# Rows of ones on ScalarE, one row of maxima through SyncE, output projections in pairs, and the last row sums ahead of the last P.V visit

### Which function is being tuned?

```python
xn = layernorm(x)                              # 1024 x 256
q, k, v = split(xn @ W_in.T + b_in)            # 16 heads of 64
q, k = rope(q), rope(k)
att = softmax(causal(q @ k.T / 8))             # per head, 1024 x 1024
att_out = concat_heads(att @ v) @ W_out.T + b_out
r = sigmoid((mu_r * xn + (1 - mu_r) * prev) @ W_r.T)
kk = relu((mu_k * xn + (1 - mu_k) * prev) @ W_k.T) ** 2
out = x + att_out + r * (kk @ W_v.T)           # prev: xn moved down by one row
```

### What does the change do?

- The two rows of ones in `k2` are written by ScalarE as an activation that copies a broadcast one, the first ahead of the layernorm, the second behind the first transposes; GpSimd's memsets go.
- GpSimd's `wlo` of unit 0 waits until VectorE has written the first half of `xn`.
- ScalarE's rounding of unit 0's first half (`hi`) is ahead of its first copy of the values.
- The DMAs of unit 6's far row of maxima are issued by SyncE.
- In slots 2 to 5 the second projection of the unit before comes right behind the first, and the third and fourth together behind the visit at step 6.
- At the end the row sums come ahead of the P.V visit, the division ahead of projection 1, and the last projection and store are done in two halves.

```diff
+PAIRED = range(2, NP - 2)
...
-        at[2, "b"] += out_project(1, prev)
-        at[5, "a"] += out_project(2, prev)
-        at[7, "a"] += out_project(3, prev)
+        if u in PAIRED:
+            at[1, "b"] += out_project(1, prev)
+        else:
+            at[2, "b"] += out_project(1, prev)
+            at[5, "a"] += out_project(2, prev)
+            at[7, "a"] += out_project(3, prev)
...
     at[6, "b"] += visit(u, 3, 4, 5) + acc(u, 5, 6)
+    if u in PAIRED:
+        at[6, "b"] += out_project(2, prev) + out_project(3, prev)
...
-    ev = [("xload", dict(q=q)) for q in range(4)] + [("first_loads", {})]
+    ev = [("xload", dict(q=q)) for q in range(4)] + [("first_loads", {}), ("row_of_ones", dict(k=0))]
...
-    ev += [("stats", dict(q=2)), ("stats", dict(q=3)), ("whi", dict(u=0)), ("wlo", dict(u=0)), ("row_of_ones", {}), ("warm", dict(k=18))]
-    ev += [("xt", dict(half=0, c=c)) for c in range(CK)]
+    ev += [("stats", dict(q=2)), ("stats", dict(q=3)), ("whi", dict(u=0)), ("wlo", dict(u=0)), ("warm", dict(k=18))]
+    ev += [("xt", dict(half=0, c=c)) for c in range(CK)] + [("row_of_ones", dict(k=1))]
...
-    ev += values(0, 0) + hi(0, 0) + [("wload", dict(u=2)), ("wvload", dict(u=2)), ("near_operands", {})] + values(1, 0) + lo(0, 0)
+    ev += hi(0, 0) + values(0, 0) + [("wload", dict(u=2)), ("wvload", dict(u=2)), ("near_operands", {})] + values(1, 0) + lo(0, 0)
...
 def ending():
     u = NP - 1
-    return visit(u, 9, 10, 11) + [("last_sum", {})] + out_project(1, u) + [("store", dict(k=1))] + [("last_norm", dict(q=q)) for q in range(2)] + \
-        [e for k in (2, 3) for e in out_project(k, u) + [("store", dict(k=k))]]
+    ev = [("last_sum", {})] + visit(u, 9, 10, 11) + [("last_norm", dict(q=q)) for q in range(2)] + out_project(1, u) + [("store", dict(k=1))]
+    ev += out_project(2, u) + [("store", dict(k=2))]
+    for t in (NT - 2, NT - 1):
+        ev += [("last_oproj", dict(k=t)), ("last_store", dict(k=t))]
+    return ev
...
-    return (e.u, e.far) == (0, 0) or e.u == NP - 1
+    return (e.u, e.far) in ((0, 0), (NP - 2, 1)) or e.u == NP - 1
...
                 pe.wait_ge(S["acc_done"], added_through(u, done_by[-1]))
+                pe.wait_ge(S["exp_done"], len(TILES) * NP)
+                pe.wait_ge(S["mask_done"], len(DIAGONAL) * NP)
...
+            def do_last_oproj(e):
+
+                g = job(e)
+                pe.wait_ge(S["piece_ready"], 2)
+                done(e, mm(g[:, 0:D], y_sb[:, P * e.k:P * e.k + P], wo_sb[:, NP - 1, :], start=True, stop=True))
...
+            def do_row_of_ones(e):
+                act.wait_ge(consts, N_CONSTS)
+                A(k2[e.k][KD:KD + 1, :, :], ones[KD:KD + 1, 0:1].rearrange("p (h t) -> p h t", h=1).broadcast_to([1, 2, T]), ACT.Copy)\
+                    .then_inc(S["row_of_ones"], 1)
...
+            def do_last_oproj(e):
+                g = take(e)
+                dve.wait_ge(S["ff_added"], e.before("ff_added"))
+                dve.wait_ge(S["o_added"], 4 * (NP - 1))
+                tt(out_acc[:, e.k, :], g[:, 0:D], out_acc[:, e.k, :], ALU.add).then_inc(S["o_added"], 1)
...
-            def do_row_of_ones(e):
-                pool.wait_ge(S["w_lo_ready"], e.before("w_lo_ready"))
-                for i in range(2):
-                    nc.gpsimd.memset(k2[i][KD:KD + 1, :, :].bitcast(F32), 1.0).then_inc(S["row_of_ones"], 1)
-                pool.wait_ge(S["row_of_ones"], 2)
...
                 pool.wait_ge(S["w_hi_ready"], e.u + 1)
+                if e.u == 0:
+
+                    pool.wait_ge(S["xn_ready"], 1)
...
+            def do_last_store(e):
+                sp.wait_ge(S["o_added"], e.before("o_added"))
+                dma(out_v[:, e.k:e.k + 1, :], out_acc[:, e.k:e.k + 1, :]).then_inc(S["stored"], 16)
```

More of the change, by code:

```diff
@@ L269 @@
 LO_DMAS = 4
-RING_KINDS = ("xt", "proj", "vproj", "sum", "last_sum", "oproj", "max", "mt", "bo", "ffk", "ffr", "ffv")
+RING_KINDS = ("xt", "proj", "vproj", "sum", "last_sum", "oproj", "last_oproj", "max", "mt", "bo", "ffk", "ffr", "ffv")
 def by_scalar(f):
@@ L311, in signals @@
         "oproj": dict(o_added=1),
+        "last_oproj": dict(o_added=1),
         "store": dict(stored=16),
+        "last_store": dict(stored=16),
         "max": dict(max_done=1),
@@ L319, in signals @@
         "xsum": dict(xT_ready=1),
-        "row_of_ones": dict(row_of_ones=2),
+        "row_of_ones": dict(row_of_ones=1),
         "xt": dict(x_hi_ready=1, x_lo_ready=1),
@@ L360, in numbered @@
                 each = 2 if kind == "ffr" else 1
-                by = {"xt": "x_lo_ready", "vproj": "v_ready", "sum": "ln_sum", "last_sum": "piece_ln", "oproj": "o_added", "max": "max_done",
+                by = {"xt": "x_lo_ready", "vproj": "v_ready", "sum": "ln_sum", "last_sum": "piece_ln", "oproj": "o_added", "last_oproj": "o_added", "max": "max_done",
                       "mt": "mrow_copied", "bo": "bo_ready", "ffk": "relu_ready", "ffr": "sig_split", "ffv": "ff_gated"}[kind]
@@ L723, in _ @@
             run(pe, dict(warm=do_warm, bo=do_bo, xt=do_xt, proj=do_proj, vproj=do_vproj, max=do_max, mt=do_mt, qk=do_qk, pv=do_pv,
-                         sum=do_sum, last_sum=do_last_sum, oproj=do_oproj, ffk=do_ffk, ffr=do_ffr, ffv=do_ffv))
+                         sum=do_sum, last_sum=do_last_sum, oproj=do_oproj, last_oproj=do_last_oproj, ffk=do_ffk, ffr=do_ffr, ffv=do_ffv))
         @block.scalar
@@ L903, in do_ffg @@
                 A(gate, gate, ACT.Exp).then_inc(S["sig_ready"], 1)
-            run(act, dict(wvhi=do_wvhi, sum=do_sum, last_sum=do_last_sum, ln=do_ln, xt=do_xt, whi=do_whi, rope=do_rope, hi=do_hi, near_operands=do_near_operands,
+            run(act, dict(row_of_ones=do_row_of_ones, wvhi=do_wvhi, sum=do_sum, last_sum=do_last_sum, ln=do_ln, xt=do_xt, whi=do_whi, rope=do_rope, hi=do_hi, near_operands=do_near_operands,
                           far_rounded=do_far_rounded, far_rest=do_far_rest, vproj=do_vproj, spread=do_spread, qk=do_qk, mt=do_mt, ffs=do_ffs, ffk=do_ffk, ffe=do_ffe, ffl=do_ffl, ffg=do_ffg))
@@ L1067, in _ @@
             run(dve, dict(bo=do_bo, stats=do_stats, ln=do_ln, xt=do_xt, wlo=do_wlo, rope=do_rope, radd=do_radd, lo=do_lo, norm=do_norm, last_norm=do_last_norm,
-                          oproj=do_oproj, max=do_max, join=do_join, ffx=do_ffx, ffr=do_ffr, ffd=do_ffd, ffv=do_ffv))
+                          oproj=do_oproj, last_oproj=do_last_oproj, max=do_max, join=do_join, ffx=do_ffx, ffr=do_ffr, ffd=do_ffd, ffv=do_ffv))
         @block.gpsimd
@@ L1176, in do_ffk @@
                 tt(relu, relu, relu, ALU.mult).then_inc(S["act_ready"], 1)
-            run(pool, dict(row_of_ones=do_row_of_ones, lo=do_lo, ln=do_ln, wlo=do_wlo, wvlo=do_wvlo, radd=do_radd, qk=do_qk, acc=do_acc, xb=do_xb, xsum=do_xsum, ffk=do_ffk))
+            run(pool, dict(lo=do_lo, ln=do_ln, wlo=do_wlo, wvlo=do_wvlo, radd=do_radd, qk=do_qk, acc=do_acc, xb=do_xb, xsum=do_xsum, ffk=do_ffk))
         @block.sync
@@ L1273, in do_store @@
                 dma(out_v[:, rows, :], out_acc[:, rows, :]).then_inc(S["stored"], 16)
+            def do_last_store(e):
+                sp.wait_ge(S["o_added"], e.before("o_added"))
+                dma(out_v[:, e.k:e.k + 1, :], out_acc[:, e.k:e.k + 1, :]).then_inc(S["stored"], 16)
             run(sp, dict(xload=do_xload, first_loads=do_first_loads, near_operands=do_near_operands, near_rest=do_near_rest,
                          far_operands=do_far_operands, operands=do_operands, operands_rest=do_operands_rest, wload=do_wload, wvload=do_wvload, mt=do_mt, ffw=do_ffw,
-                         store=do_store))
-            sp.wait_ge(S["stored"], 16 * 4)
+                         store=do_store, last_store=do_last_store))
+            sp.wait_ge(S["stored"], 16 * 5)
 def kernel(L0_attn_x, L0_attn_W_in, L0_attn_b_in, L0_attn_W_out, L0_attn_b_out, L0_ffn_W_r, L0_ffn_W_k, L0_ffn_W_v,
```

### What does the profiler show before the change?

How to read it: one execution, slowest core, us unless ns; L and a number is a source line. 1 busy time by engine, 2 the same in 40 slices (tenths; PEclk the granted TensorE clock), 3 DMA queues, 4 the chain that set the end, 5 groups by cost and what they waited for, 6 DMA issues and landing times. The chain is left out here.

```text
span 363.1 us, 6081 instructions; the slowest of 8 cores (359.2 to 363.4 us)
## 1 busy us (share of the span) xinstructions
PE 344.3 (95%) x1721; PEld 233.3 (64%) x1723; DVE 245.5 (68%) x539; ACT 164.8 (45%) x331; POOL 271.2 (75%) x356
## 2 busy tenths in 40 slices
PE   8688899999999999999999999999998999999995
PEld 3475578746755676757675768576765665676653
DVE  3786684588657747884698568848767469664743
ACT  1342632553445335542656163615364374636441
POOL 1748887779877977796779857985699758693670
PEclk9899999999999999999999999999999999999999
DMA  6896488004940492029600960096028700000002
GB/s 140 239 208 155 116 173 193 16 0 93 218 98 0 115 216 52 0 51 220 136 4 14 223 141 0 1 211 139 2 87 194 157 1 2 1 0 2 0 29 88
DMA packets 18672, 33.89 MB, mean 93 GB/s; under 512 B 4048, under 2 KB 11216, under 8 KB 18640
## 3 DMA queue, kind: packets, MB, share of 16 engines
q1 hardware_dynamic: 17632, 32.28, 38.8%
q10 hardware_dynamic: 1008, 1.23, 1.4%
HBM read 7.22 MB, written 1.05 MB: 23 GB/s over the span
## 5 line engine op out<-in xcount | busy, mean ns | idle before, releaser
L1160 POOL TENSOR_TENSOR acc_sb<-acc_sb,p_sb 128x512 f32<-128x512 f32 (+3 forms) x154 | 154.6, 1034 | 24.1 <-PE y_ps L662 24.1
L863 ACT ACTIVATE p_sb<-st_ps 128x512 f32<-128x512 f32 (+3 forms) x160 | 73.2, 468 | 85.2 <-PE st_ps L649 71.7
L648 PE MATMUL st_ps<-q,k 128*128 128x512 f32 (+1 forms) x192 | 74.9, 391 | 1.8 <-ACT p_sb L863 1.4
L1024 DVE CUSTOM_DVE_ANT_0 masked<-g_ps,mask_b 128x256 bf16<-128x256 f32 (+3 forms) x128 | 61.1, 499 | 13.7 <-PE g_ps L627 13.2
L627 PE MATMUL g_ps<-k,q 128*128 128x384 f32 (+3 forms) x192 | 63.4, 376 | 4.2 <-DMA k<-parts 1.9
L649 PE MATMUL st_ps<-q,k 65*128 65x512 f32 (+1 forms) x192 | 67.0, 349 | 0.0
L662 PE MATMUL y_ps<-p_sb,v 128*64 128x512 f32 (+3 forms) x320 | 58.1, 471 | 1.3 <-POOL p_sb L1147 1.3
L1028 DVE TENSOR_REDUCE far_low<-g_ps 128x1 f32<-128x384 f32 (+1 forms) x64 | 41.7, 652 | 23.4 <-PE g_ps L627 23.4
L627 PEld LDWEIGHTS g_ps<-k,q 128*128 128x128 f32 (+1 forms) x192 | 35.4, 189 | 28.8 <-issue 14.5
L662 PEld LDWEIGHTS y_ps<-p_sb,v 128*64 128x64 f32 x320 | 22.1, 136 | 37.2 <-issue 29.3
L1010 DVE TENSOR_TENSOR out_acc<-g_ps,out_acc 128x512 f32<-128x512 f32 x32 | 22.0, 689 | 34.6 <-PE g_ps L694 34.4
(11 more groups left out here) (113 smaller groups left out, 520.7 us busy)
## 6 DMA issues: line engine op xcount, KB each, us to landing
k<-parts SPq DMA_DIRECT2D x84, 128.0 KB, 4.0
q<-parts SPq DMA_DIRECT2D x28, 256.0 KB, 4.1
q<-parts SPq DMA_DIRECT2D x32, 128.0 KB, 3.9
w_raw<-wqk SPq DMA_DIRECT2D x7, 256.0 KB, 4.1
out_acc<-x SPq DMA_DIRECT2D x4, 256.0 KB, 5.5
wv_raw<-wv SPq DMA_DIRECT2D x4, 256.0 KB, 5.2
wo_sb<-wo SPq DMA_DIRECT2D x1, 1024.0 KB, 7.5
k<-parts SPq DMA_DIRECT2D x16, 64.0 KB, 2.5
```

Source lines behind the costliest of these rows:

```text
L648: mm(st, k1[s][:, h, P * j:P * j + P], q_sb[s][:, 0, h, q], start=True, stop=False)
L863: A(probs(e.n), st_ps[e.n % 2][:, c0:HALF], ACT.Exp, scale=SCALE).then_inc(S["exp_done"], 1)
L1024: ins = nc.vector.tensor_tensor_reduce(out=masked[:, e.before("max_done") % 2, 0:width], in0=g[:, 0:width], in1=mask_b[:, HALF - width:HAL ...
L1160: tt(a, a, probs(e.n), ALU.add).then_inc(S["acc_done"], 1)
```

### What were the times without the change?

| what | value |
|---|---|
| time of the profiled execution | 365.93 us |
| its span, slowest core | 363.4 us (cores 359.2 to 363.4) |
| granted clock of the cores | 0.982 to 0.995 |
| PE, DVE, ACT, POOL busy | 95%, 68%, 45%, 75% |
| warm-up matmuls, 15 in a row | from 2.42 us for 4.22 us |
| last P.V visit of the last unit starts | 351.42 us |
| last row sums: first matmul, first Ln on them | 352.76 us, 355.13 us |
| last addition to out_acc | 359.35 us for 0.69 us |
| longest waits of PE's matmuls, 80 to 345 us | st_ps <- ACT p_sb 1.4 us in 3; g_ps <- DVE far_low 1.0 us in 3 |

### What was predicted before the run?

TensorE, busy 95% of the span, was taken as the bound, with the chain of waits setting the time at both ends. Gains of 1.9 (beginning), 1.6 (pairs), 1.5 (end) and 0.2 (SyncE row) made 5.2 us: 360.8 us, range 359.0 to 363.2.

### Did it help?

New time over old: 1.0113, so slower.

The changed kernel takes 370.05 us (median of 6 runs, 367.81 to 371.94) against 365.66 us before (6 runs, 365.14 to 366.44): ratio 1.0113, 95% interval 1.0084 to 1.0143. It is slower by about 4 us; I had forecast 360.8 us. The spans of the cores in its profiled execution are 363.8 to 369.1 us, and were 359.2 to 363.4 us.

The account below looks back on a forecast made before the run.

Parts of the forecast that it names:

- The saving of 2.3 us by pairs: Units 2 to 5: pairing projections avoids a 0.19 us cost of leaving plain float32 at 12 places, 2.3 us.
- the term of 1.6 us: Net gain counted for the paired projections: 2.3 us saved, some of it returned by fuller ring banks and VectorE's additions.
- 0.7 us in all for fuller banks and additions: Part of the pairs' saving that fuller ring banks and VectorE's additions were expected to give back.
- The beginning: First half's layernorm: with GpSimd quiet, four tiles take 1.5 us instead of 3.94; 1.9 us counted after possible delays.
- The end: Last unit: sums' Ln and Exp run under P.V, division starts earlier, last addition is half as long; 1.5 us counted.
- The row through SyncE: Steady part: issuing the row from SyncE frees about 1.4 us of ScalarE's issuing; 0.2 us gain counted.
- The way to the other side: Pairs fill the ring, TensorE waits 0.6 us at each of eight pairs, DMAs swallow the beginning's gain: 367 us; slower 0.02.

### Why was the prediction wrong?

The main cause of the measured loss is the pairs of output projections in units 2 to 5. Added alone to the kernel before they make it slower by 0.90% (0.60 to 1.21), about 3.3 us; with all of the change but the pairs the kernel is at 0.9951 of before (0.9902 to 1.0). In the profiles the stretch that holds them goes from 131.0 us to 134.6 us.

- **The saving of 2.3 us by pairs doesn't exist.** I read the 0.47 us of the first matmul behind a lone projection, against 0.28 for the next, as a price of leaving plain float32 that a pair pays once: 12 places, 0.19 us each. It is the last part of the projection's own work: a lone projection holds TensorE for 0.86 us, two for 1.72, and a pair for 1.74. The code has two matmuls of 256 columns in each projection (not four, as the description of the kernel has it), and the trace two records for each of these, so four records of 0.215 us. The Trainium skill (FP8 and Floating Point Precision, TensorE Precision Notes) says that true FP32 takes 4 passes through the array; an estimate from that page, with one column a cycle, is 2 x 4 x 256 columns at 2.4 GHz, 0.85 us. The trace agrees with 0.86, and leaves nothing for a switch. This was the step that failed: the term of 1.6 us that I counted as a gain was a loss of about 3.3 us.
- **Moving work on a full engine took it away from ahead of waits.** In the kernel before TensorE was busy for 18.40 of 18.40 us in the half of unit 4 in which a pair would later stand, with DMAs and VectorE only just ready. By the landings in the trace of the kernel before, unit 4's far row was there 0.4 to 0.6 us ahead of the scores that read it, and the last operands of unit 3's second head 0.1 to 0.4 us ahead of the maxima on seven of eight cores; matmuls that do wait start 0.24 and 0.14 us behind these landings, so 0.2 to 0.4 us were free in the one place, and 0 to 0.2 us in the other. In unit 5 it was 0 to 1.0 us. The second projection had stood between the transpose of the far row and the scores that need the row; put ahead of the transpose, it starts the row's DMA that much later, and the scores wait 0.3 to 0.9 us in unit 4 on all cores, and 0.15 us in unit 2 on three. With only the first and second projections paired the stretch was 0.8 us longer. The third had stood ahead of the second head's maxima; without it these come up 0.86 us sooner, ahead of their operand DMAs, and wait 0.1 to 0.5 us in unit 3 on six cores and 0.7 to 1.0 us in unit 5 on five. (On two of the six the profile names VectorE as what ended the wait; on core 0 the last operands landed 0.13 us ahead of the start, and the bank had been free for 1.6 us.) The Trainium skill (DMA: Bandwidth & Descriptors, Rules for kernel authors) advises to issue a DMA early, compute, and wait late; the trace shows the reverse move and its price.
- **VectorE was no slack engine where it counted.** I allowed 0.7 us in all for fuller banks and additions. It is busy 68% on the average, but without a break from the end of the third P.V visit of a unit to the multiplication that frees the bank for the values' matmuls. With only the third and fourth projections paired, behind that visit, every half unit that holds them is 0.3 us longer even without a DMA wait, and the stretch 2.7 us longer. With the same pair ahead of the second head's maxima all DMA waits went, but the values' matmuls waited 0.5 us for VectorE in each unit and the stretch was 134.2 us. So being together is not shown to cost anything by itself; both places are worse than the single ones.
- **The beginning was read from one core.** I expected the four layernorm tiles of the first half to take 2.4 us less once GpSimd is quiet, and counted 1.9 us of it. On core 0 they do: 1.38 us and not 3.94. But in the kernel before only three of eight cores had 3.94 us; on the other five GpSimd started too late to disturb them, and they had 1.38 us already. In the three profiles with the old beginning it was 6 cores of 24, in the five with the new one none of 40. First scores start at 38.8 us on the mean of those five profiles and 39.6 us on the three, 0.9 us of the 1.9 that I counted. The time is that of the slowest core, and the latest core of each profile starts them at 41.3 us on the mean with the new beginning and 41.4 with the old one. The operand DMAs don't come earlier by as much as the arithmetic: in the profiled execution of the change five cores waited 2.0 to 4.6 us for them.
- **The end was right in kind and a little large.** I counted 1.5 us; the mean core gained 0.9 us from the last unit's first sums to its end, and the last addition came 1.1 us sooner on core 0, since the wait for the last masks took 0.45 us. That stretch took 17.9 to 18.7 us on the mean of the cores in the five other kernels with the new end, against 19.0 us in both with the old one: a gain of 0.3 to 1.1 us.
- **The row through SyncE gave nothing that shows** (0.2 us counted). Ahead of unit 5's last sums TensorE waited 0.90 us for ScalarE and then 0.77 us for GpSimd before; after the change it waits 1.94 us for GpSimd alone.
- **The way to the other side was named, with the right mechanism in part and a chance that was far too small.** I wrote that pairs could make TensorE wait 0.6 us for VectorE at each of eight pairs, with the beginning's gain lost, and lead to 367 us, and gave slower 2%. Its own terms come to 367.5 us with the 1.6 us of the pairs kept, and to 369.1 us without them. The larger waits were for DMAs, and not for a full ring: how long before their use the DMAs land was never looked at.

Open: the kernel without pairs at 0.9951 and the pairs alone at +0.90% give 1.004, and the whole change measured 1.0113 (1.0084 to 1.0143). It was not run again beside the others. In its profile the mean core is 3.3 us longer than before and the slowest 5.7 us: the rest lies in the spread of the cores. The slowest has the latest first scores (42.7 us, against 40.7 on the latest core before) and one of the two longest stretches with the pairs (135.3 us). The long stretch of half clock, below, fell on cores 0 and 2, which were not the slowest. Whether the late start comes with the whole change more often isn't shown.

### What carries over to other kernels?

On an engine that is never idle, a piece of work gains nothing by standing beside its like unless its own price falls; count it over a whole run of records, up to the second instruction behind it, before calling a long record a cost of switching. Then ask what the piece was covering where it stood: the DMA that lands behind it, and the other engine's chain that frees the next bank. Where all cores run one program and the slowest counts, look at the rows of every core before sizing a gain at the start, and take it from the latest one.

### What did the runs show of the hardware?

- VectorE's normalisation of four 128x256 tiles took 3.94 us where GpSimd's subtraction and memset ran beside it and 1.38 us where they came later, both in the same execution on different cores. The subtraction into `parts` took from 0.68 to 1.79 us for the same 128x512 shape. The Trainium skill (SBUF — State Buffer, SBUF: two separate sides) tells of a port pair that GpSimd and, for some of its operations, VectorE lock against each other for a whole instruction; the first pair of numbers agrees, and the second wasn't looked into.
- The granted clock fell to its lower level, 1.2 GHz, for some microseconds on some cores from about 280 us, at the change from unit 5 to unit 6, in both kernels: on cores 0, 1 and 3 before, for 3.4 us; after, for 6.8 us on cores 0 and 2 and for 3.4 us on cores 4 and 7. The windows of 2 us of core 0 of the changed kernel (the clock is the third number from the right, 0.50 is half speed):

```profile
280.00:282.00 2.00, 1.87 (x8) 0.57 (x8) 1.40 (x2) 0.72 (x2) 2.00 (x2) 0.87 1.00 256
282.00:284.00 2.00, 1.45 (x7) 0.63 (x5) 0.69 (x1) 0.50 (x1) 2.00 (x7) 0.50 1.03 215
284.00:286.00 2.00, 2.00 (x5) 1.64 (x6) 0.00 (x0) 0.00 (x0) 1.43 (x3) 0.50 1.05 211
286.00:288.00 2.00, 2.00 (x6) 1.54 (x6) 0.00 (x0) 0.28 (x1) 0.00 (x0) 0.50 0.92 199
288.00:290.00 2.00, 2.00 (x11) 1.76 (x10) 0.64 (x4) 0.92 (x2) 1.60 (x2) 0.92 0.05 14
```

  TensorE had stood idle for 1.94 us, up to 280.13 us, for GpSimd's sums. From the first sums of unit 5 to those of unit 6 this core took 40.0 us, and core 1, where the same wait of 1.93 us was followed by full clock, 37.4 us: 2.6 us for one such long fall of the clock. The short falls cost 0.5 to 0.8 us each (37.8 to 38.1 against 37.3 us before, 37.9 and 38.1 against 37.4 after). Why some cores keep their clock through the same wait stays open.
